# Attention slots with one more stage of lag, and another order of the work inside a slot

### What does this kernel compute?

```python
scores = jnp.einsum('bhqd,bhkd->bhqk', q_is, k_is) * scale      # 16 heads of 16, causal
attn = jax.nn.softmax(scores + causal, axis=-1)
is_ctx = (attn @ v_is) @ Wo_is + bo_is
cs_ctx = softmax(q_cs @ k_cs * scale) @ v_cs @ Wo_cs + bo_cs    # against 4 condition tokens
gate = jax.nn.sigmoid(jnp.concatenate([is_ctx, cs_ctx], axis=-1) @ Wgate + bgate)
x = _ln(z + gate * cs_ctx + (1.0 - gate) * is_ctx, ln1_g, ln1_b)
ffn = gelu(x @ W1 + b1) @ W2 + b2
x = _ln(x + ffn, ln2_g, ln2_b)
return x @ Wout + bout
```

### What was edited?

Every pair's second feed-forward product (`ff_down`), x2 turn and output product come one slot later: `summed` is the pair three slots back, `closed` the pair four back. In TensorE's list `ff_down` of the pair three back, the x1 turn, the projection and the output product stand between the scores and the transposes. The QKV tiles and the folding stand between the transposes and the value products, and the first feed-forward product and the x2 turn come last, with one more tile behind them in two of the four slots. The first value tile of a chunk moves into the last slot of the chunk before. The lists of VectorE, ScalarE and GpSimd follow, some waits are replaced, and a fourth slot of drain is added.

```diff
@@ -918,8 +918,7 @@
                     slot(c, p)
             for c in range(NCH - 1, NCH + 1):
                 for p in range(PAIRS):
-                    if c < NCH or p < 3:
-                        slot(c, p)
+                    slot(c, p)
 
         def back(c, p, lag):
 
@@ -1085,7 +1084,7 @@
                     pe.wait_ge(row_done, 2)
                 else:
                     pe.wait_ge(abias_done, PAIRS * c - 3)
-                    pe.wait_ge(gelu_done, count(FT * PAIRS * (c - 1)))
+                    pe.wait_ge(y_done, count(PAIRS * c - 5))
                 apart(pe)
                 for r in range(4):
                     rows = slice(32 * r, 32 * r + 32)
@@ -1113,8 +1112,10 @@
                 x.then_inc(kq_ps, 1)
 
             def value_tile(n, i):
-                if since(n, 1):
+                if i == 1:
                     pe.wait_ge(abias_done, PAIRS * n)
+                elif since(n, 1):
+                    pe.wait_ge(qt_done, KT * n + 1)
                 else:
                     pe.wait_ge(vw_done[0], 2)
                 for b in range(2):
@@ -1192,6 +1193,8 @@
                 if i == 0:
                     pe.wait_ge(v0_done, 4 * (q + 1))
                     pe.wait_ge(v1_done, 4 * (q + 1))
+                if i == 3 and before(q, NCH - 1):
+                    pe.wait_ge(v0_done, 4 * (q + 2))
                 if i == 1 and before(q, NCH - 1):
                     pe.wait_ge(vw_done[0], 2 * (q + 2))
                 if i == 2 and before(q, NCH - 1):
@@ -1214,14 +1217,13 @@
             def turn_x1(q, i):
                 u = PAIRS * q + i
                 pe.wait_ge(xh1, u + 1)
-                pe.wait_ge(xout_done, count(KT * (u - 1)))
+                pe.wait_ge(x2t_done, count(KT * (u - 1)))
                 turn(ln1, x1t_ps)
 
             def turn_x2(q, i):
                 u = PAIRS * q + i
                 pe.wait_ge(xh2, u + 1)
-                if not (isinstance(u, int) and u == UNITS - 1):
-                    pe.wait_ge(x1t_done, KT * (u + 2))
+                pe.wait_ge(xout_done, KT * u)
                 turn(ln2, x2t_ps)
 
             def ff_up(q, i):
@@ -1230,8 +1232,10 @@
                 pe.wait_ge(y_done, u)
                 if isinstance(u, int) and u == 0:
                     pe.wait_ge(ld_w, LD_W)
-                if i == 0 and before(q, NCH - 1):
-                    pe.wait_ge(vw_done[1], 2 * (q + 2))
+                if isinstance(u, int) and u == 0:
+                    pe.wait_ge(vw_done[1], 4)
+                if i == 3 and before(q, NCH - 2):
+                    pe.wait_ge(vw_done[1], 2 * (q + 3))
                 for half in range(2):
                     for j in range(4):
                         f = 4 * half + j
@@ -1242,8 +1246,6 @@
 
             def ff_down(q, i):
                 u = PAIRS * q + i
-                if i == 3 and before(q, NCH - 2):
-                    pe.wait_ge(vw_done[1], 2 * (q + 3))
                 for k in range(FT):
                     if k % 4 == 0:
                         pe.wait_ge(gelu_done, FT * u + k + 4)
@@ -1253,6 +1255,7 @@
             def out_proj(q, i):
                 u = PAIRS * q + i
                 pe.wait_ge(x2t_done, KT * (u + 1))
+                pe.wait_ge(x1t_done, KT * (min(u + 3, UNITS) if isinstance(u, int) else u + 3))
                 for m in range(KT):
                     for k in range(KT):
                         x = mm(psum[:, 3, m * P:(m + 1) * P], wout[:, k, m * P:(m + 1) * P], x2T[:, k, :],
@@ -1260,43 +1263,44 @@
                 x.then_inc(wout_ps, 1)
 
             def slot(c, p):
-                projected, fed, closed = back(c, p, 1), back(c, p, 2), back(c, p, 3)
+                projected, fed, summed, closed = (back(c, p, lag) for lag in (1, 2, 3, 4))
+                last = not before(c, NCH - 1)
                 if opens(c):
                     scores(c, p)
                 if first_slot(c, p, 0):
                     gate_weights()
                     bias_rows()
                     fold_values(0)
+                    value_tile(0, 0)
+                if summed:
+                    ff_down(*summed)
                 if fed:
                     turn_x1(*fed)
                 if projected:
                     project(*projected)
-                if fed:
-                    ff_up(*fed)
-                if p == 1 and before(c, NCH - 1):
-                    fold_values(c + 1)
-                if closed:
-                    turn_x2(*closed)
-                if opens(c):
-                    if p == 0:
-                        value_tile(c, 0)
-                    if p == 2 and before(c, NCH - 1):
-                        key_tile(c + 1, 0)
-                    if p == 3 and before(c, NCH - 1):
-                        query_tile(c + 1, 0, 4)
-                    transposes(c, p)
                 if closed:
                     out_proj(*closed)
                 if opens(c):
+                    transposes(c, p)
                     if p == 0:
                         value_tile(c, 1)
-                    if p == 2 and before(c, NCH - 1):
-                        key_tile(c + 1, 1)
-                    if p == 3 and before(c, NCH - 1):
+                    if p == 1 and not last:
+                        fold_values(c + 1)
+                    if p == 2 and not last:
+                        key_tile(c + 1, 0)
+                    if p == 3 and not last:
+                        query_tile(c + 1, 0, 4)
                         query_tile(c + 1, 1, 4)
                     pv(c, p)
                 if fed:
-                    ff_down(*fed)
+                    ff_up(*fed)
+                if summed:
+                    turn_x2(*summed)
+                if opens(c):
+                    if p == 2 and not last:
+                        key_tile(c + 1, 1)
+                    if p == 3 and not last:
+                        value_tile(c + 1, 0)
 
             pe.wait_ge(ld_first, LD_FIRST)
             for g in range(KT):
@@ -1471,7 +1475,8 @@
                         op1=ALU.add).then_inc(xout_done, 1)
 
             def slot(c, p):
-                projected, closed = back(c, p, 1), back(c, p, 3)
+                projected, summed, closed = (back(c, p, lag) for lag in (1, 3, 4))
+                last = not before(c, NCH - 1)
                 if opens(c):
                     maxima(c, p)
                     shift(c, p)
@@ -1479,26 +1484,26 @@
                     gate_weights()
                     bias_rows()
                     fold_copy(0)
-                if closed:
-                    add_ff(*closed)
                 if opens(c):
                     sums(c, p)
-                if closed:
-                    normalise(1, ln2, *closed, rstd2, xh2)
                 if projected:
                     add_bias(*projected)
-                if p == 1 and before(c, NCH - 1):
-                    fold_copy(c + 1)
+                if summed:
+                    add_ff(*summed)
                 if opens(c):
                     copy_pT(c, p)
+                    if p == 1 and not last:
+                        fold_copy(c + 1)
                 if projected:
                     fuse(*projected)
+                if summed:
+                    normalise(1, ln2, *summed, rstd2, xh2)
                 if closed:
                     residual(*closed)
                 if opens(c):
                     if p == 0:
                         values(c)
-                    if p == 3 and before(c, NCH - 1):
+                    if p == 3 and not last:
                         queries(c + 1, 4)
                 if projected:
                     normalise(0, ln1, *projected, rstd1, xh1)
@@ -1524,7 +1529,7 @@
                 ac(kT[:, g, :], psum[:, 4 + g, :], ACT.Identity, bias=col("bk_is", g)).then_inc(kt_done, 1)
 
             def values(n):
-                act.wait_ge(pv_ps, PAIRS * n)
+                act.wait_ge(pv_ps, count(PAIRS * n - 2))
                 act.wait_ge(v_ps, 2 * n + 1)
                 for half in range(2):
                     for h2 in range(2):
@@ -1594,30 +1599,33 @@
                        bias=cols[:, c0:c0 + 1]).then_inc(gelu_done, 1)
 
             def slot(c, p):
-                projected, fed, closed = back(c, p, 1), back(c, p, 2), back(c, p, 3)
-                if fed:
-                    copy_x1(*fed)
+                projected, fed, summed = (back(c, p, lag) for lag in (1, 2, 3))
+                last = not before(c, NCH - 1)
                 if opens(c):
                     exps(c, p)
                 if first_slot(c, p, 0):
                     fold_copy(0)
+                    values(0)
+                if fed:
+                    copy_x1(*fed)
+                if projected:
+                    gate(*projected)
+                if opens(c):
+                    copies(c, p)
+                    if p == 1 and not last:
+                        fold_copy(c + 1)
+                    if p == 2 and not last:
+                        key_tile(c + 1, 0)
```

(26 more changed lines are left out.)

### What does the profiler show before the change?

The page is one execution under the profiler, slowest core; times in us unless marked ns, Lnnn a source line. Parts: engine busy times, 40 slices in busy tenths (PEclk is TensorE's granted clock), DMA queues, the critical chain, the costliest instruction groups (busy, mean ns, idle before and its releaser), DMA issues. The chain is left out here.

```text
span 1091.5 us, 26255 instructions
## 1 busy us (share of the span) xinstructions
PE 988.1 (91%) x9518; PEld 732.2 (67%) x9518; DVE 581.6 (53%) x1473; ACT 494.7 (45%) x1293; POOL 191.5 (18%) x359
## 2 busy tenths in 40 slices
PE   6789899899899899899899986899999999998688
PEld 4567777677777777767667774577777777774445
DVE  2565656656656666656756652344444444443464
ACT  0244545545455464554645541434444444442444
POOL 1012222122212222222121221111111111110000
PEclk9989999999999999999999998999999999998889
DMA  8331121131221221121211022900000000000013
GB/s 272 108 111 20 59 78 27 53 80 38 67 63 38 63 58 47 51 56 58 58 38 40 9 86 62 162 13 14 14 13 13 14 14 12 14 14 11 2 39 116
DMA packets 72496, 57.49 MB, mean 53 GB/s; under 512 B 41216, under 2 KB 57088, under 8 KB 72448
## 3 DMA queue, kind: packets, MB, share of 16 engines
q1 hardware_dynamic: 72448, 56.84, 20.5%
HBM read 35.71 MB, written 12.71 MB: 44 GB/s over the span
## 5 line engine op out<-in xcount | busy, mean ns | idle before, releaser
L474 PE MATMUL psum<-arena 128*64 128x384 f32 x1024 | 201.4, 488 | 3.4 <-DVE arena L653 2.9
L1239 PEld LDWEIGHTS psum<-arena 128*128 128x128 f32 x1024 | 116.9, 192 | 16.7 <-issue 13.0
L1239 PE MATMUL psum<-arena 128*128 128x128 f32 x1024 | 121.9, 277 | 5.4 <-DVE arena L1444 3.2
L1250 PE MATMUL psum<-arena 128*128 128x256 f32 x512 | 118.9, 385 | 0.0
L480 PEld LDWEIGHTS psum<-arena 128*64 128x64 f32 x1024 | 72.0, 135 | 67.2 <-issue 67.2
L1250 PEld LDWEIGHTS psum<-arena 128*128 128x128 f32 x512 | 94.6, 190 | 14.3
L1386 DVE TENSOR_REDUCE arena<-psum 128x16 f32<-128x1024 f32 x32 | 39.2, 1225 | 119.3 <-PE psum L1154 119.3
L1575 ACT ACTIVATE arena<-psum,arena 128x128 f32<-128x128 f32 x64 | 25.8, 453 | 163.4 <-PE psum L1211 163.4
L1678 POOL TENSOR_TENSOR arena<-arena 128x1 f32<-128x1 f32 x64 | 35.1, 548 | 325.1 <-DVE arena L1455 325.1
L793 ACT ACTIVATE arena<-psum 128x256 f32<-128x256 f32 x64 | 24.6, 384 | 146.4 <-PE psum L474 146.4
L480 PE MATMUL psum<-arena 128*64 128x128 f32 x1024 | 90.2, 272 | 0.0
(11 more groups left out here) (169 smaller groups left out, 1956.7 us busy)
## 6 DMA issues: line engine op xcount, KB each, us to landing
arena<-in_xT SPq DMA_DIRECT2D x16, 512.0 KB, 3.7
vw_dram<-arena SPq DMA_DIRECT2D x32, 256.0 KB, 4.0
arena<-vw_dram SPq DMA_DIRECT2D x64, 128.0 KB, 2.8
arena<-arena SPq DMA_DIRECT2D x64, 64.0 KB, 2.4
arena<-in_x_nat SPq DMA_DIRECT2D x8, 512.0 KB, 3.5
arena<-taps_dram SPq DMA_DIRECT2D x2, 2048.0 KB, 19.1
arena<-arena SPq DMA_DIRECT2D x128, 32.0 KB, 2.9
out<-arena SPq DMA_DIRECT2D x16, 256.0 KB, 2.2
```

What stands on the lines that cost most here:

```text
L474: x = mm(psum[64 * h:64 * h + 64, 2 + r, 0:3 * P], src[:, k, :], w[:, k, 0:3, h * P:(h + 1) * P], start=False, stop=w is wh2 and k == 1, s ...
L1239: x = mm(psum[:, 6 + half, j * P:(j + 1) * P], w1[:, k, f * P:(f + 1) * P], x1T[:, k, :], start=k == 0, stop=k == 1)
L1250: x = mm(psum[:, 6, 0:D], hT[:, k, :], w2[:, k, :], start=k == 0, stop=k == FT - 1)
```

### How long did it take before?

| What | Value |
|---|---|
| time, median of three runs | 1092.62 us (1088.18 to 1095.69) |
| profiled execution: its own time, its span | 1093.25 us, 1091.5 us |
| TensorE matmul, busy (share of the span) | 988.1 us (91%) |
| TensorE matmul, busy from 0 to 640 us, mostly the attention slots | 573.46 us |
| VectorE, ScalarE, GpSimd, busy | 581.6, 494.7, 191.5 us |
| mean granted TensorE clock | 0.977 of full speed |
| SBUF-to-SBUF transfer of 64 KB, from issue to landing | 2.4 us (median) |

### What did the forecast say?

The prediction took the tensor engine, running its list in order and stopping for other engines, to bound the attention slots: 1092.6 - 43 + 17 + 4, or 1071 us, put at 1069 as the residual may come sooner; range 1051 to 1085.

### Did it help?

Change in run time: -3.1%.

The changed kernel takes 1058.59 us (median of four runs, 1053.53 to 1059.44) against 1090.40 us before: a ratio of 0.9692, with a 95% interval of 0.9641 to 0.9744. That is 31.8 us less, 10 us more of a gain than the sum in the prediction gave and inside its range. The two profiled executions have spans of 1091.5 and 1057.6 us, 33.9 us apart; from the last output product of the attention to the end they agree within 1 us, so the whole difference lies in the attention slots.

The account below looks back on a forecast made before the run.

Parts of the forecast that it names:

- Nearly all stops inside the slots go: Attention slots: tensor engine's waits for other engines nearly all vanish, 1.55 us a slot, 43 us over 28 slots.
- the older work between the scores and the transposes: Tensor engine's list in each slot: 8 to 9 us of older work outlasts the softmax of some 7 us.
- The scores wait at six borders for the keys: Chunk borders: keys land at about 23.3 us, so next scores wait 2.5 to 3 us, about 17 us in all.
- The 15.3 us into a slot at which the residual was put: Fourth slot: the last residual, which the residual rows' load awaits, put at 15.3 us, where it ran before the change.
- The last chunk and the drain: End of attention: no tile covers the last chunk's copies and the drain has one more stage, about 4 us lost.
- The first term: Attention slots: nearly all listed tensor engine stops go, 43 us gained.
- the second: Six chunk borders: scores wait for late keys, about 17 us lost.
- the third: Last chunk's uncovered copies and one more drain stage, about 4 us lost.

### Why was the prediction right, and where its sum was off?

The forecast was 1069 us, in a range from 1051 to 1085; the kernel went from 1090.40 to 1058.59 us. The main cause of the gain is that the tensor engine, which runs its list in order, hardly stops inside the slots any more: the idle time listed for it in a middle chunk of four slots fell from 6.06 to 0.84 us, apart from one new stop. At six chunk borders the scores wait 2.1 to 3.0 us for the keys, whose transfers stand in the queue behind the load of the residual rows. With that stop taken out, by issuing the keys ahead of the residual rows, the changed kernel took 1035.47 us, about 55 us less than before; as it stands, the stop and the slower clock behind it gave 23.1 us of that back.

That needs both halves of the change. With only the tiles and the folding moved behind the transposes and no added lag it took 1076.38 us, 15 us less; with only the lag, the keys issued first and the tiles in their old places, 1073.25 us, 19 us less. (In the two kernels without the added lag no scores product waits for a transfer, so they can be compared with the two that have the lag and issue the keys first.) The lag fills the time of the softmax and moves the x2 turn away from its normalisation; but it also takes away the first feed-forward product, which stood between the projection and the tile, and then the tile waits 1.30 us for the bias addition that frees its bank. Only with the tile behind the transposes is that wait covered, and the tile in turn covers the copies of the transposes: with the lag and all tiles ahead of the transposes the kernel took 1129.52 us, more than before, of which some 36 us are the stops at the borders and the slower clock behind them (an estimate from its slots). One piece was not varied alone: the output product stands ahead of the transposes in the changed kernel and behind them in the two runs with one half each, so how much of the 55 us hangs on its place is not shown.

Point by point:

- *Nearly all stops inside the slots go; they were listed as 34.2 us over 22 slots, or 1.55 us a slot, 43 us in all.* The mechanism was right, the size too small: this is the mis-sized term. With the borders clear, a chunk went from 78.33 to 70.28 us (16.25, 16.49, 17.91 and 19.64 for its slots), 2.0 us a slot where 1.55 was forecast. By the spans it is 1091.5 - 1035.4 = 56.1 us net of the longer drain, some 58 without it. The 1.55 came from the listed idle time, and a part of each wait is not listed as idle: of that chunk's 8.05 us only 5.22 had stood in the list (6.06 before, 0.84 left). The timelines of a third slot show it, before and after the change (L1239 and L1243 are the first feed-forward product, L1211 and L1214 the turn, L1105 and L1104 the key tile):

```profile
227.21 3.81 PE L1239 MATMUL psum<-arena 128*128 128x128 f32 x32
231.64 0.43 PE L1211 MATMUL psum<-arena 128*128 128x128 f32 x2 [0.62 <-DVE arena L1459]
232.43 1.98 PE L1105 MATMUL psum<-arena 128*128 128x512 f32 x4 [0.35 <-DVE arena L1422]
```

```profile
220.50 3.84 PE L1243 MATMUL psum<-arena 128*128 128x128 f32 x32
224.17 0.38 PE L1214 MATMUL psum<-arena 128*128 128x128 f32 x2
224.39 1.88 PE L1104 MATMUL psum<-arena 128*128 128x512 f32 x4
```

  From the start of the first feed-forward product to the start of the turn it is 4.43 us before and 3.67 after: 0.76 us gone where 0.62 was listed as idle. From the turn to the key tile it is 0.79 and 0.22: 0.57 gone where 0.35 was listed. The slot lost 1.78 us, and its list had 0.97. What is missing from the list stands in the trace as busy time: for the same 9518 matmuls PE's busy time fell from 988.1 to 975.9 us, and to 969.8 us with the borders clear, at the same mean granted clock as before (0.977). So 18.3 of the 56.1 us had been booked as busy. The Trainium skill (Perfetto Trace Analysis, Identifying the Most-Contended Engine) says that the share of matmul busy time is no good measure of how close the engine is to its peak, and points to the achieved share of peak operations and to the share of the weight loads instead. This trace agrees as far as it goes: the matmul share went from 91% to 92%, and to 94% with the borders clear, while the share of the weight loads rose from 67% to 70% and 72%.

  One length on the way was too large: the older work between the scores and the transposes was put at 8 to 9 us. The listed durations add up to 8.4 us, but they overlap: from start to start (227.76 to 235.03 us, in a fourth slot) it is 7.3 us. It still covers the softmax, whose last step on VectorE ahead of the transposes (L1410) ends at 234.27, but by under 1 us.

- *The scores wait at six borders for the keys, which stand in the queue behind a load that waits for the residual, 17 us.* Right in mechanism. The keys were expected 23.3 us into the fourth slot, with the engine done 20.4 us into it; in a middle chunk it was done at 19.7 and the scores began at 22.1. Both came early, so that the stop itself was close is in part luck. (The 15.3 us into a slot at which the residual was put were those of the pair before the last; the last pair's own residual ran 15.4 us into its slot, at 237.90 after 222.48, so nothing hung on that. After the change it ran at 13.3.) The stops were 2.98, 2.42, 2.40, 2.53, 2.39 and 2.11 us, 14.8 together. What the term left out is the clock behind them: in four of the six, the first slot took 17.78 to 17.89 us instead of 16.25, 6.3 us together. Issuing the keys ahead of the residual rows gave 23.1 us.

- *The last chunk and the drain, 4 us.* The drain grew by about 2 us (from the end of the last slot to the end of the last output product, 30.5 us before, 32.5 after). The last chunk did not lose: its value products wait 1.46 us for their copies, as feared, but its slots went from 16.62 to 16.0 us, because the stops of the x2 turn and of the output product went (0.5 and 0.6 us as listed, and more by start-to-start times).

The first term was some 15 us too small, the second some 6 too small and the third 2 too large: together 11 us more were won than the sum gave (10 by the measured times). The two large errors ran against each other, and that the total came as close as it did is in part luck.

### What carries over to other kernels?

A stage of lag moves a product away from the result it waits for, but it also changes what stands in front of everything else: look up for each step in the new list what frees its bank or buffer, and how much work lies between the two. Measure a stop by the time from start to start of the same two groups with and without it, as the listed idle time leaves a part of it out. And when a result comes one stage later, follow every transfer that waits for it, and all that stands behind that transfer in its queue: here two lines in the wrong order gave back 23 of 55 us.

### What did the runs show of the hardware?

A stop of 2.4 us can cost 1.5 us more behind it. In the changed kernel the tensor engine had been busy without a gap up to 245.91 us (2.91 of the 3.00 us from 243 to 246) and then stood for 2.42 us; during the stop the granted clock was still 1.00, behind it 0.63 over 3.7 us, then 0.89 over 3.0, then 1.00 again. Over the 3.7 us behind the kernel's six stops (2.98, 2.42, 2.40, 2.53, 2.39 and 2.11 us) it was 0.54, 0.63, 0.74, 1.00, 0.67 and 1.00. With all tiles ahead of the transposes the stops were 3.8 to 4.1 us, and behind each of the six the clock was at 0.50 to 0.68. A stop of 4.07 us up to 359.94 us was followed by a stretch wholly at the lower of the two levels, 1.2 instead of 2.4 GHz (view by stretches: from and to, length, busy time and instructions of PE, PEld, DVE, ACT and POOL, granted clock, DMA share, GB/s):

```profile
356.00:360.00 4.00, 0.06 (x4) 0.09 (x8) 0.00 (x0) 2.77 (x5) 0.00 (x0) 0.83 0.49 77
360.00:364.00 4.00, 4.00 (x31) 2.51 (x32) 1.10 (x1) 0.00 (x0) 0.00 (x0) 0.50 0.00 0
364.00:368.00 4.00, 4.00 (x18) 3.36 (x17) 3.01 (x7) 1.21 (x2) 0.00 (x0) 0.82 0.00 0
```

The Trainium skill (TensorE: Matmul & The Clock Gate, HAM oscillation) describes a kernel that falls back to the slow clock at every wait for a transfer. Here that holds for most borders of the changed kernel and not for all: a stop of 2.39 us brought the clock down and one of 2.53 us did not. With the lag and the old tiles even a stop of 1.73 us, one of six of 1.72 to 1.83 us, was followed by 0.64 over 4.75 us. So the length of the stop alone does not decide it; what does stays open.
